# Native fp32 score matmuls with norms from VectorE, and stores per unit, in a channel-attention kernel

## The diff under test

T is kept as one fp32 tile `t_full` (with the sums and the mean as two further columns) in place of a high and a low part, and `w_full` holds the unsplit weights. The scores are one native fp32 matmul for each side and block of 128 channels. The squared norms are made by VectorE, which multiplies T by the weights and adds three blocks up, and by matmuls against a column of twos, which add over the partitions. Query-side scores are read as a tile of their own, and a third set of rows is transposed and multiplied in when the logits are made. The output has four stages of one unit each and is stored unit by unit. Masks and small tiles are laid out anew.

```diff
 def store(s, j):
-    sp.wait_ge(evacuated, UNITS * s.b + NT * (j + 1))
-    sp.dma_start(ov[bass.ds(s.b, 1), :, :, j * CH:(j + 1) * CH].rearrange(
-        "a p t n -> p (a t) n"), staged[:, j % 2, :, :]).then_inc(out_stored[j % 2], 16)
+    for o in range(NT):
+        u = NT * j + o
+        sp.wait_ge(evacuated, UNITS * s.b + u + 1)
+        sp.dma_start(ov[bass.ds(s.b, 1), :, o, j * CH:(j + 1) * CH].rearrange("a p n -> p (a n)"),
+                     staged[:, u % STAGES, :]).then_inc(out_stored[u % STAGES], 16)
...
 def turn(s, j):
     if j == 5:
-        wait_count(pe, query_rows_ready, n + 1)
+        wait_count(pe, rows_read, n + 1)
...
 def s_block(s, blk, turns):
-    for k in range(NT):
-        three_passes(bank[:, 0:KQ + 4], (wT_hi[:, k, blk, 0:P], wT_lo[:, k, blk, 0:P]),
-                     (t_hi[:, buf, k, 0:KQ + 4], t_lo[:, buf, k, 0:KQ + 4]), k == 0, False, skip=True)
-    for k in range(NT):
-        three_passes(bank[:, P:KQ], (t_hi[:, buf, k, 0:P], t_lo[:, buf, k, 0:P]),
-                     (wT_hi[:, k, blk, P:KQ], wT_lo[:, k, blk, P:KQ]), False, k == NT - 1, skip=True)
-    for k in range(NT):
-        last = three_passes(bank[:, KQ + 4:KQ + 8 + P], (wT_hi[:, k, blk, P:KQ], wT_lo[:, k, blk, P:KQ]),
-                            (t_hi[:, buf, k, P:KQ + 4], t_lo[:, buf, k, P:KQ + 4]), k == 0, k == NT - 1)
+    width = P + 2
+    for side, moved in ((0, 1), (1, 0)):
+        for k in range(NT):
+            nc.tensor.matmul(bank[:, side * width:(side + 1) * width],
+                             w_full[:, k, blk, side * P:(side + 1) * P], t_full[:, buf, k, moved, :],
+                             start=k == 0, stop=k == NT - 1, skip_group_check=True)
+    pe.wait_ge(product_sums_ready, NT * s.b + blk + 1)
+    for side in range(2):
+        last = nc.tensor.matmul(bank[:, 2 * width + side:2 * width + side + 1],
+                                product_sums[blk][:, side * P:(side + 1) * P], twos,
+                                start=True, stop=True, skip_group_check=True)
     last.then_inc(s_done, 1)

 def turn_scores(s, turns):
+    for n, (src, bank) in enumerate(((st, bank_c), (key_rows[:, 0, :, :], bank_d), (key_rows[:, 1, :, :], bank_f))):
         ...
+        last = nc.tensor.transpose(bank[:, C:C + P], key_rows[:, 2, n, :], ident[:, :])
...
-def t_high(s, blk):           # ScalarE
+def t_copy(s, blk):
     act.wait_ge(t_done, NT * s.b + blk + 1)
     if blk == 2:
         act.wait_ge(s_done, NT * s.b + 1)
+        act.wait_ge(products_ready, NT * s.b + 1)
+    else:
+        wait_count(act, s_done, NT * s.b)
+    nc.scalar.activation(t_full[:, blk % 2, 0:2, :, 0:P], ..., ACT.Copy, scale=rstd)
+    nc.scalar.activation(t_full[:, blk % 2, 2, :, 0:P], ..., ACT.Copy, scale=rstd).then_inc(t_ready, 1)
...
-def t_low(s, blk):            # VectorE
-    dve.wait_ge(t_hi_ready, NT * s.b + blk + 1)
-    ...
+def norm_products(s, blk):
+    dve.wait_ge(t_ready, NT * s.b + blk + 1)
+    wait_count(dve, product_sums_ready, NT * s.b + blk)
+    nc.vector.tensor_tensor(products, t_full[:, blk % 2, :, :, 0:P], w_full[:, :, blk, :],
+                            ALU.mult).then_inc(products_ready, 1)
+    dve.wait_ge(products_ready, NT * s.b + blk + 1)
+    nc.vector.tensor_reduce(product_sums[blk], products.rearrange("p i o -> p o i"), AX.X,
+                            ALU.add).then_inc(product_sums_ready, 1)

 def read_scores(s, blk):
+    for v in range(2):
+        nc.vector.tensor_copy(ws[:, v, :, blk], sides[:, :, P + v])
+    nc.vector.tensor_copy(norm2.rearrange("p (s b) -> p s b", s=2)[:, :, blk],
+                          bank[:, 2 * (P + 2):2 * (P + 2) + 2])
+    nc.vector.tensor_copy(st[:, blk, :], sides[:, 0, 0:P])
+    nc.vector.tensor_copy(query_side[blk], sides[:, 1, 0:P]).then_inc(s_read, 1)

 def make_logits(s):
+    for blk, bank in enumerate((bank_c, bank_d)):
+        nc.vector.tensor_tensor(query_side[blk], query_side[blk], bank[:, C:C + P], ALU.mult)
     link(nc.vector.tensor_tensor(st, v[1], sum_q..., ALU.mult))
     link(nc.vector.tensor_tensor(st, v[0], st, ALU.add))
     dve.wait_ge(query_rows_ready, s.b + 1)
+    nc.vector.tensor_tensor(query_side[2], query_side[2], bank_f[:, C:C + P], ALU.mult).then_inc(rows_read, 1)
+    dve.wait_ge(rows_read, s.b + 1)
+    for blk in range(NT):
+        last = nc.vector.tensor_tensor(st[:, blk, :], st[:, blk, :], query_side[blk], ALU.add)
+    link(last)
     link(nc.vector.tensor_tensor(st, st, query_rows, ALU.add))
...
 def evacuate(s, u):           # ScalarE
-    if o == 0:
-        wait_count(act, out_stored[j % 2], 16 * ((NCH // 2) * s.b + j // 2))
+    wait_count(act, out_stored[u % STAGES], 16 * ((UNITS // STAGES) * s.b + u // STAGES))
```

More of the change, by code:

```diff
@@ L65, in conv_attention_program @@
     KQ = 2 * P
+    STAGES = 4
     assert PCH == P and NT == 3 and C % GROUPS == 0 and B % 2 == 0 and NCH == 8
@@ L95, in conv_attention_program @@
         x_lo = sb("x_lo", [P, 2, NT, CH], F32R)
-        staged = sb("staged", [P, 2, NT, CH])
+        staged = sb("staged", [P, STAGES, CH])
         wT_hi = sb("wT_hi", [P, NT, NT, KQ], F32R)
@@ L104, in conv_attention_program @@
         m_lo = sb("m_lo", [P, 2, NT, C], F32R)
-        g_hi = sb("g_hi", [P, NT, CG], F32R)
-        g_lo = sb("g_lo", [P, NT, CG], F32R)
+        g_hi = sb("g_hi", [P, NT, C], F32R)
+        g_lo = sb("g_lo", [P, NT, C], F32R)
         xT_hi = sb("xT_hi", [P, 2, CG], F32R)
         xT_lo = sb("xT_lo", [P, 2, CG], F32R)
-        t_hi = sb("t_hi", [P, 2, NT, KQ + 4], F32R)
-        t_lo = sb("t_lo", [P, 2, NT, KQ + 4], F32R)
-        work = sb("work", [P, 3 * C])
+        w_full = sb("w_full", [P, NT, NT, KQ])
+        t_full = sb("t_full", [P, 2, NT, 2, P + 2])
+        work = sb("work", [P, 5 * C])
         ident = sb("ident", [P, P])
-        own_head = sb("own_head", [P, P])
+        own_head = sb("own_head", [P, P // HEAD])
         group_avg = sb("group_avg", [P, P])
         squares = sb("squares", [P, NT * CH], mybir.dt.bfloat16)
-        small = sb("small", [P, 100])
+        small = sb("small", [P, 103])
         st = work[:, 0:C].rearrange("p (b e) -> p b e", b=NT)
-        key_rows = work[:, C:3 * C].rearrange("p (v b e) -> p v b e", v=2, b=NT)
+        key_rows = work[:, C:4 * C].rearrange("p (v b e) -> p v b e", v=3, b=NT)
+        products = work[:, C:3 * C].rearrange("p (i o) -> p i o", i=NT)
+        product_sums = (work[:, P:P + KQ], work[:, 3 * C:3 * C + KQ], work[:, 3 * C + KQ:3 * C + 2 * KQ])
+        query_side = [work[:, 4 * C + (NT - 1 - blk) * P:4 * C + (NT - blk) * P] for blk in range(NT)]
         query_rows = work[:, C:2 * C].rearrange("p (b e) -> p b e", b=NT)
@@ L123, in conv_attention_program @@
         p1_bv = work[:, 2 * C:3 * C]
-        m_full = work[:, :].rearrange("p (t o) -> p t o", t=NT)
+        m_full = work[:, 0:3 * C].rearrange("p (t o) -> p t o", t=NT)
         cursor = [0]
@@ L148, in conv_attention_program @@
         w_sums = cols(12)
-        norm2 = cols(6)
         eff_bias = cols(6)
@@ L152, in conv_attention_program @@
         norm_b = cols(6)
+        key_cols = norm2 = cols(6)
         rnorm = cols(6)
[L154 to L158, removed]
-        ones_col = xT_hi[:, 0, C:C + 1].bitcast(F32)
[L160 to L167, removed]
+        row_cols = small[:, cursor[0] - 12:cursor[0] - 3]
+        sums3 = cols(3)
+        twos = cols(1)
+        sum_q, rq_temp = norm_b[:, 0:NT], norm_b[:, NT:2 * NT]
+        neg_max, exp_sum = newton_a[:, 0:NT], newton_a[:, NT:2 * NT]
+        ones_col = xT_hi[:, 0, C:C + 1].bitcast(F32)
+        kq_bias = small[:, 82:88].rearrange("p (s b) -> p s b", s=2)
+        kq_bias_flat = small[:, 82:88]
+        assert cursor[0] <= 82, cursor
+        temp = small[:, 88:91]
+        bp = small[:, 91:94]
+        bv = small[:, 94:97]
+        bias = small[:, 97:103]
         main_bank = [ctx.enter_context(nc.psum_tensor(f"main{i}", [P, CH], F32)) for i in range(3)]
@@ L183, in conv_attention_program @@
         x_loaded = [sem(f"x_loaded{s}") for s in range(XSLOTS)]
-        out_stored = [sem(f"out_stored{s}") for s in range(2)]
+        out_stored = [sem(f"out_stored{s}") for s in range(STAGES)]
         consts_step = sem("consts_step")
@@ L214, in conv_attention_program @@
         g_lo_ready = sem("g_lo_ready")
-        t_cols_hi = sem("t_cols_hi")
-        t_cols_lo = sem("t_cols_lo")
+        sums_ready = sem("sums_ready")
+        t_cols_ready = sem("t_cols_ready")
         t_done = sem("t_done")
-        t_hi_ready = sem("t_hi_ready")
-        t_lo_ready = sem("t_lo_ready")
+        t_ready = sem("t_ready")
+        products_ready = sem("products_ready")
+        product_sums_ready = sem("product_sums_ready")
         s_done = sem("s_done")
@@ L224, in conv_attention_program @@
         query_rows_ready = sem("query_rows_ready")
+        rows_read = sem("rows_read")
         logits_ready = sem("logits_ready")
@@ L267, in gram_parts @@
             gram_c = gram_b[:, CG - P:2 * CG - 3 * P]
```

(114 more changed lines are left out.)

## What the kernel has to compute

```python
h = group_norm(x)                                   # 32 groups
v = conv1x1(h, v_w, v_b)                            # 384 -> 384, 4096 positions, 12 heads of 32 channels
q, k = split(conv1x1(mean_pool_2x2(h), qk_w, qk_b)) # 1024 positions
q, k = q / max(|q|, 1e-12), k / max(|k|, 1e-12)     # norms over positions
attn = softmax(q @ k.T * temperature)               # 32 x 32 in each head
out = x + conv1x1(attn @ v, proj_w, proj_b)
```

## Where the time went without the edit

| what | before |
|---|---|
| median of 3 runs (lowest to highest) | 1478.54 us (1476.6 to 1480.4) |
| span of the profiled execution | 1481.7 us |
| granted TensorE clock, mean | 0.981 |
| TensorE busy | 1416.8 us (96%) |
| VectorE busy | 978.8 us (66%) |
| ScalarE busy | 882.1 us (60%) |
| chain that ended last: TensorE, VectorE, ScalarE | 91%, 4%, 1% |
| one output unit on that chain, 674.14 to 676.19 us | 2.05 us |
| loads of x, one for each chunk | 128 of 768 KB, 4.7 us to landing |
| stores of y, one for each chunk | 128 of 768 KB, 3.8 us to landing |

### Its profile

The page is one execution under the profiler, slowest core; times in us unless marked ns, Lnnn a source line. Parts: engine busy times, 40 slices in busy tenths (PEclk is TensorE's granted clock), DMA queues, the critical chain, the costliest instruction groups (busy, mean ns, idle before and its releaser), DMA issues.

```text
span 1481.7 us, 23447 instructions
## 1 busy us (share of the span) xinstructions
PE 1416.8 (96%) x8011; PEld 1242.5 (84%) x8011; DVE 978.8 (66%) x2222; ACT 882.1 (60%) x1456; POOL 2.6 (0%) x12
## 2 busy tenths in 40 slices
PE   3679999999999999999999999999999999999998
PEld 3668989888798988889888897988889888888887
DVE  5675676777666686666667666677766677666441
ACT  4546465666656566564756746566564756756464
POOL 0000000000000000000000000000000000000000
PEclk9779999999999999999999999999999999999999
DMA  9212344353434344343444434344343444432123
GB/s 319 86 43 93 121 151 146 131 171 136 162 110 152 137 160 166 114 166 112 152 149 143 164 120 151 125 154 171 126 152 109 149 150 158 167 123 107 65 107 128
DMA packets 105661, 205.47 MB, mean 139 GB/s; under 512 B 5936, under 2 KB 7088, under 8 KB 105520
## 3 DMA queue, kind: packets, MB, share of 16 engines
q1 hardware_dynamic: 104192, 201.35, 38.8%
q10 hardware_dynamic: 1328, 2.36, 0.5%
HBM read 103.03 MB, written 100.66 MB: 137 GB/s over the span
## 4 chain that ended last, share of the span: by engine, by line
PE 91%; DVE 4%; issue 2%; ACT 1%; DMA 1%; DVEq 0%; SPq 0%; ACTq 0%
PE main L367 17%; PE main L369 17%; PE main L368 17%; PE bank_d L369 3%; PE bank_d L368 3%; PE bank_d L367 3%; PE bank_f L368 3%; PE bank_f L369 3%; PE bank_f L367 3%; PE bank_f L411 3%; PE bank_c L367 2%; PE gram_b L369 2%; PE gram_b L368 2%; PE bank_c L369 2%; PE bank_c L368 2%
## 5 line engine op out<-in xcount | busy, mean ns | idle before, releaser
L621 ACT ACTIVATE staged<-main,small 128x512 f32<-128x512 f32 x384 | 263.7, 687 | 419.3 <-PE main L369 419.3
L367 PE MATMUL main<-x_hi,m_hi 128*128 128x512 f32 x1152 | 472.8, 410 | 2.8 <-issue 2.0
L369 PE MATMUL main<-x_hi,m_lo 128*128 128x512 f32 x1152 | 453.5, 394 | 0.0
L368 PE MATMUL main<-x_lo,m_hi 128*128 128x512 f32 x1152 | 451.7, 392 | 0.0
L811 DVE SCALAR_TENSOR_TENSOR x_lo<-xs,small,x_hi 128x1536 fp32r<-128x1536 f32 x128 | 232.6, 1818 | 191.8 <-ACT x_hi L610 191.3
L369 PEld LDWEIGHTS main<-x_hi,m_lo 128*128 128x128 f32 x1152 | 217.6, 189 | 48.8
L367 PEld LDWEIGHTS main<-x_hi,m_hi 128*128 128x128 f32 x1152 | 218.4, 190 | 43.8 <-issue 3.7
L368 PEld LDWEIGHTS main<-x_lo,m_hi 128*128 128x128 f32 x1152 | 218.8, 190 | 40.0
L824 DVE TENSOR_REDUCE pooled<-xs 128x384 f32<-128x1536 f32 x128 | 223.6, 1747 | 38.2 <-DMA xs<-x 25.8
L610 ACT ACTIVATE x_hi<-xs,small 128x1536 fp32r<-128x1536 f32 x128 | 201.2, 1572 | 0.0
L633 ACT ACTIVATE squares<-xs,small 128x1536 bf16<-128x1536 f32 x128 | 200.3, 1565 | 0.0
(11 more groups left out here) (188 smaller groups left out, 2362.9 us busy)
## 6 DMA issues: line engine op xcount, KB each, us to landing
xs<-x SPq DMA_DIRECT2D x128, 768.0 KB, 4.7
y<-staged SPq DMA_DIRECT2D x128, 768.0 KB, 3.8
xs<-L_conv_qk_w ACTq DMA_DIRECT2D x1, 1152.0 KB, 7.7
xs<-L_conv_v_w ACTq DMA_DIRECT2D x1, 576.0 KB, 11.4
xs<-L_conv_proj_w ACTq DMA_DIRECT2D x1, 576.0 KB, 13.7
small<-L_conv_temperature SPq DMA_DIRECT2D x4, 0.4 KB, 8.5
small<-L_conv_qk_b SPq DMA_DIRECT2D x2, 1.5 KB, 6.6
small<-L_conv_v_b SPq DMA_DIRECT2D x1, 1.5 KB, 5.0
```

Source lines behind the costliest of these rows:

```text
L367: nc.tensor.matmul(dst, lhs[0], rhs[0], start=start, stop=False, skip_group_check=skip)
L368: nc.tensor.matmul(dst, lhs[0], rhs[1], start=False, stop=False, skip_group_check=skip)
L369: return nc.tensor.matmul(dst, lhs[1], rhs[0], start=False, stop=stop, skip_group_check=skip)
L621: nc.scalar.activation(staged[:, j % 2, o, :], main_bank[u % 3][:, :], ACT.Identity, bias=bias[:, NT * s.parity + o:NT * s.parity + o + 1] ...
```

## Timing with the edit

Change in run time: -2.3%.

The changed kernel takes 1442.60 us, the median of four runs (1441.46 to 1443.25), against 1478.28 us for the kernel before in the same comparison: a ratio of 0.9767, with a 95% interval of 0.9748 to 0.9786. That is 35.7 us less; forecast were 1438 us, within 1420 to 1460.

The account below looks back on a forecast made before the run. TensorE, busy 96% of the span, was taken as the bound: 1478.5 - 56 (55 us from score blocks net of transposes, about 1 us from the last store) + 17 of new waits = 1439 us; predicted 1438 us, range 1420 to 1460.

Parts of the forecast that it names:

- Score blocks: Score stage on TensorE: one block falls from 3.09 us to 1.76 us, 4.0 us less an image.
- Three more transposes: Transposes of the scores on TensorE: three more an image give back 0.33 us.
- New waits: Turns of the next image behind VectorE's new work: 0.8 us and 0.4 us of stall, 17 us on 14 images.
- The forecast's terms for turn 3: Unit 12, from T block 2's end: copy 1.3, products and sums 2.1, read 1.1, together 4.6 us; about 0.8 us stall.
- The last store shrinks to a third, about 1 us more: Last output store: shrinks to a third, for a gain of about 1 us more.
- The first image: No term of its own; net 3.66 us was counted over some 15 images whose chain runs beside TensorE-bound units.
- The way to a slower time: VectorE reaches the turns' reads several us late, two turns stall over 4 us an image: 1490 us; slower, chance 0.05.

## Afterwards

### Why the prediction was right in sign and size, and where it missed

The main cause of the 35.7 us is that the score blocks cost TensorE less. TensorE was busy for 96% of the span before, so what left its queue left the time: 9.26 us of score blocks an image became 5.22 us, and the way from one image's projection to the next, where no loop returns, fell from 86.6 to 84.6 us. With the stores made small in the kernel before, that way stayed at 86.6 us and the kernel took 1467.5 us; what is left, from there to 1442.6 us, is the score stage's. The second cause is the smaller store, 12.4 us by itself.

- **Score blocks, forecast 3.09 us to 1.76 us each:** measured 3.09 to 1.75 us. The price read from the trace before held: a native matmul, 0.65 us with 384 columns as two records, took 0.22 us with 130. A split matmul of 128 columns cost as much as one of 260, 0.11 to 0.12 us. The Trainium skill ("FP8 and Floating Point Precision", TensorE Precision Notes) says that true fp32 takes four passes through the array; an estimate from that page, four times 130 columns at 2.4 GHz, is 0.217 us, and the trace agrees with 0.22 us.
- **Three more transposes, forecast 0.33 us:** measured 0.92 to 1.25 us, 0.33 us.
- **New waits, forecast 0.8 us at turn 3 and 0.4 us at turn 5, 17 us in all:** a turn transposes one chunk of the next image's pooled pixels on TensorE and waits for VectorE to have read the bank. The mechanism was right, VectorE's program order ahead of a turn, and the total near (1.4 to 1.55 us an image, some 21 us), but the places were not. The forecast's terms for turn 3 add up to 4.5 us, not 4.6, with the products and sums at 2.1 us where it had priced them at 1.9 us; they measured 0.96 and 1.04 us. Turn 3 costs 0.29 us, turn 5 0.5 to 0.65 us, and two turns that the forecast left out cost 0.39 us (turn 2) and 0.22 us (turn 6). With the products of block 0 one unit later on VectorE, turn 2's wait went and the kernel took 1432.8 us. With VectorE reading the scores' row in the turns' bank ahead of its other products, turn 5's wait went, but more than half of it came back at turn 6, and the kernel took 1439.9 us: 2.7 us less, not 7.
- **"The last store shrinks to a third, about 1 us more":** this is the step that failed. It looked for the gain of small stores at the end of the kernel alone, and put the returns of the loop at nothing. With the smaller stores alone the kernel before took 12.4 us less, and with only the last store of each image cut in three it took 7.9 us less (ratio 0.9952, interval 0.9935 to 0.9970). The end of the kernel gave 1.7 us; most of the rest lies at the five returns of the loop over pairs of images. There VectorE stood still for 2.46 to 2.52 us where a store of 768 KB had just gone out, and for 1.3 to 1.6 us with stores of 256 KB; TensorE waited up to 2.00 us for it before, and its granted clock fell to its lower level in four returns of five (0.51 in the 3.3 us behind one of them). That a smaller last store shortens VectorE's wait is shown. That the wait is the fetch of instructions, held up behind the store's packets, is argued, but the traces fit it: two packets of an instruction queue move some 2 us ahead of VectorE's first instruction at each return, in the kernel before right behind the store's last packets, and with the store cut in three while VectorE is still busy. The Trainium skill ("Runtime: NRT & Kernel Launch", Instruction fetch mechanics) says that a taken branch out of the current pages forces a DMA fetch of the target before execution goes on; the trace agrees so far that the wait stands at each return and at no other step between images.
- **The first image, forecast to cost nothing:** its chain has no units beside it, and there the products delay what stands behind them. Its projection began at 107.0 us in the changed kernel, and at 100.6 to 103.2 us in the kernel before and the two with smaller stores only: 4 to 6 us given back. Not all of that is the chain's, whose first matmul came at 49.5 us against 46.9 to 48.0 us. From that matmul to the projection the changed kernel took 57.5 us, the three others 53.7 to 55.3 us, and the changed kernel with the products cut down 52.2 us.

The errors of the sum went against each other: 11 us of gain from the stores that it did not have, against 4 to 6 us lost in the first image and another 4 to 5 us of waits. That 1438 us came within 5 us of the time is in part luck. Some 3 to 5 us of the account stay open; runs of the kernel before alone ranged from 1473.8 to 1483.1 us over the comparisons.

The way to a slower time, several microseconds of wait an image, needed more than the 3.7 us that the score blocks and transposes gain; the runs show 1.4 to 1.55 us.

### What to carry to other kernels

Where TensorE is the bound, price a change by what each matmul adds to the engine's chain of waits, read from a row of the same kind and a near width: a split matmul here cost the same 0.11 to 0.12 us with 128 and with 260 columns, a native one 0.17 us with one column, 0.22 us with 130 and 0.65 us with 384, so 16 records for 27 was the gain. Work handed to a half-idle VectorE is paid for where its program order puts it: look for the turns, reads and first chains that stand behind it, since VectorE at 72% busy on average was at 92% from turn 4 to turn 6, and more than half of a wait removed there came back at the next turn. Read the steps with a loop's return apart from the others: here one store, sent out just ahead of the return, cost 1.0 to 2.8 us of such a step.

### What the runs showed of the hardware

- With a store of 768 KB sent out just ahead of the return of a loop, VectorE waited there for 2.46 to 2.52 us; with stores of 256 KB, 1.3 to 1.6 us. Cutting that one store in three was enough.
- TensorE's granted clock fell to its lower level after idle times of 1.75 to 2.00 us in the middle of a dense stream (0.51 in the 3.3 us behind one of them), and did not after 1.55 us; from the shift matmul to the first turn it then took 6.03 to 6.05 us instead of 4.42 us.
- Multiplying 768 elements took VectorE 0.96 us, and adding them up in threes, with a stride between the three, 1.04 us.
